# Layer 3 of a decoder: maxima of both half arrays issued together, projections split by GpSimd

## The edit

Batch 0 keeps its way of splitting q and k. For batches 1 to 3 ScalarE copies the projection, with bias, whole into the tile of the low parts; GpSimd then writes the high part from it and subtracts it in place, and TensorE takes the bank again after ScalarE's copy. A fill takes two banks and issues the matmuls and mask matmuls of both heads by turns. Values and outputs are made two tiles to a bank. The scaling of the layer norm goes from VectorE to ScalarE, with a shift that VectorE makes. GpSimd now follows the list too. Batch 0's second rotation is written into `ctx`. In phases with g = 1 and 2 the pieces of the next batch stand in another order, and at g = 2 SyncE sends the maxima of the next phase before its heads. The core of the diff:

```diff
@@ -1145,6 +1145,13 @@
 
 
 FILLS = fill_pieces()
+
+
+def split_by_pool(name):
+
+    return name[0] == "qk" and name[1] > 0
+
+
...
@@ -1162,13 +1169,13 @@
     def fills(G):
         side = []
         for n, (t, c, w, zs) in enumerate(FILLS):
-            side += [(("fill", G, n, p), len(zs) * w / 0.96 + 110) for p in range(2)]
+            side.append((("fill", G, n), 2 * (len(zs) * w / 0.96 + 110)))
             if n == EARLY + 2:
                 side.append((("mt", G, 0), 100))
         return side + [(("mf", G, 0), 100)]
 
     def values(b, c):
-        return [(("x", b, c, k), 700) for k in range(CT)] + [(("v", b, t), 500) for t in range(c * TPC, (c + 1) * TPC)]
+        return [(("x", b, c, k), 700) for k in range(CT)] + [(("v", b, tt), 900) for tt in range(c * TPC // 2, (c + 1) * TPC // 2)]
 
     def rotated(b, c):
...
@@ -1208,16 +1216,16 @@
         if g == 0 and b > 0:
             extra, begin = output(b - 1, range(CHUNKS)), 0.22
         if g == 1 and b + 1 < B:
-            extra = rotated(b + 1, 0) + values(b + 1, 0) + rotated(b + 1, 1)
+            extra = rotated(b + 1, 0) + values(b + 1, 0)[0:CT] + rotated(b + 1, 1) + values(b + 1, 0)[CT:]
         if g == 2 and b + 1 < B:
-            extra = heads(b + 1, 0) + values(b + 1, 1)
+            extra = values(b + 1, 1)[0:CT] + heads(b + 1, 0) + values(b + 1, 1)[CT:]
         if g == 3 and b + 1 < B:
             extra = heads(b + 1, 1)
         if G == PHASES - 1:
             extra, begin = output(B - 1, range(CHUNKS - 1)), 0.55
         after = G * len(mine)
         side = merged(fills(G + 1) if G + 1 < PHASES else [], extra, begin)
-        weight = [4 * min(CHUNK, (c + 1) * CHUNK - j * P) / 1.2 + 600 for _, c, j in mine]
+        weight = [4 * min(CHUNK, (c + 1) * CHUNK - j * P) / 1.2 + 400 for _, c, j in mine]
         spent, put = 0.0, 0
         for i, (_, c, j) in enumerate(mine):
...
@@ -1438,10 +1462,12 @@
                         load_maxima(0, c)
                     for G in range(PHASES):
                         b, g = divmod(G, GROUPS)
-                        if G + 2 < PHASES:
+                        if G + 2 < PHASES and g != 2:
                             load_heads(G + 2)
                         if G + 1 < PHASES:
                             load_maxima(G + 1, 0)
+                        if G + 2 < PHASES and g == 2:
+                            load_heads(G + 2)
                         if G == 0:
                             load_x(2)
...
@@ -1382,6 +1395,10 @@
 
                 return 16 * (b // XS_RING3 + (b % XS_RING3 > 0))
 
+            def rotated_at(b, c):
+
+                return ctx[:, 0:TPC, :] if (b, c) == (0, 1) else rope[:, :, :]
+
             def in_pairs(x):
...
@@ -1460,7 +1486,7 @@
                         i = at[name]
                         if i >= RING3:
                             before = slots[i - RING3]
-                            if before[0] in ("v", "mt"):
+                            if before[0] in ("v", "mt") or split_by_pool(before):
                                 pe.wait_ge(act_read, by_act[before])
                             else:
                                 pe.wait_ge(dve_read, by_dve[before])
...
-                        ps = take(("v", b, t))
-                        pe.wait_ge(dve_read, by_dve["x", b, t // TPC, CT - 1])
-                        for k in range(CT):
-                            last = mm3(nc, ps[:, 0:C], [z[:, k, t % TPC * P:(t % TPC + 1) * P] for z in xT],
-                                       [z[:, k, 2 * C:3 * C] for z in W], k == 0, k == CT - 1)
+                    def project_v(b, tt):
+                        ps = take(("v", b, tt))
+                        pe.wait_ge(dve_read, by_dve["x", b, 2 * tt // TPC, CT - 1])
+                        for i in range(2):
+                            t = (2 * tt + i) % TPC
+                            for k in range(CT):
+                                last = mm3(nc, ps[:, i * C:(i + 1) * C], [z[:, k, t * P:(t + 1) * P] for z in xT],
+                                           [z[:, k, 2 * C:3 * C] for z in W], i == 0 and k == 0, i == 1 and k == CT - 1)
                         last.then_inc(slot_ps, 1)
 
                     def project_qk(b, m, c):
@@ -1497,28 +1525,29 @@
                                        [z[:, k, c * CHUNK:(c + 1) * CHUNK] for z in rT], k == 0, k == CT - 1)
                         last.then_inc(slot_ps, 1)
 
-                    half_of_last = [1]
-
-                    def fill(G, n, p):
+                    def fill(G, n):
                         t, c, wd, zs = FILLS[n]
-                        ps = take(("fill", G, n, p))
+                        ps = [take(("fill", G, n, p)) for p in range(2)]
                         if n == 0:
                             pe.wait_ge(heads_in[G % RING3], heads_ready(G))
                         diag = c == t // TPC
-                        rows = slice(HALF * p, HALF * p + 3 * D3)
                         for i, z in enumerate(zs):
-                            last = nc.tensor.matmul(ps[:, i * wd:(i + 1) * wd], qs[G % RING3][rows, z, t * P:(t + 1) * P],
-                                                    ks[G % RING3][rows, z, c * CHUNK:c * CHUNK + wd],
-                                                    start=(i == 0), stop=(not diag and i == len(zs) - 1))
+                            for p in range(2):
+                                rows = slice(HALF * p, HALF * p + 3 * D3)
+                                last = nc.tensor.matmul(ps[p][:, i * wd:(i + 1) * wd], qs[G % RING3][rows, z, t * P:(t + 1) * P],
+                                                        ks[G % RING3][rows, z, c * CHUNK:c * CHUNK + wd],
+                                                        start=(i == 0), stop=(not diag and i == len(zs) - 1))
+                                if not diag and i == len(zs) - 1:
+                                    last.then_inc(slot_ps, 1)
                         if diag:
-                            part = ps[:, 0:len(zs) * wd].rearrange("p (z w) -> p z w", w=wd)
-                            rows = slice(HALF * p, HALF * (p + 1))
                             for half in range(2):
-                                turned = int(half != p)
-                                last = nc.tensor.matmul(part[:, :, wd - P + HALF * half:wd], identb[rows, turned, :],
-                                                        w["maskb"][rows, turned, 0:len(zs), HALF * half:P], start=False, stop=(half == 1))
-                        last.then_inc(slot_ps, 1)
-                        half_of_last[0] = p
+                                for p in range(2):
+                                    rows, turned = slice(HALF * p, HALF * (p + 1)), int(half != p)
+                                    part = ps[p][:, 0:len(zs) * wd].rearrange("p (z w) -> p z w", w=wd)[:, :, wd - P + HALF * half:wd]
+                                    last = nc.tensor.matmul(part, identb[rows, turned, :], w["maskb"][rows, turned, 0:len(zs), HALF * half:P],
+                                                            start=False, stop=(half == 1))
+                                    if half == 1:
+                                        last.then_inc(slot_ps, 1)
 
...
                             rows = slice(HALF * p, HALF * p + 3 * D3 + 1)
                             last = nc.tensor.matmul(psS[z][:, p, 0:wd], ks[G % RING3][rows, z, j * P:(j + 1) * P],
                                                     qs[G % RING3][rows, z, lo:lo + wd], start=True, stop=not diag)
                         if diag:
                             for half in range(2):
-                                for p in both:
+                                for p in range(2):
                                     rows, turned = slice(HALF * p, HALF * (p + 1)), int(half != p)
                                     last = nc.tensor.matmul(psS[z][:, p, 0:HALF * (half + 1)], identb[rows, turned, :],
                                                             w["maskTb"][rows, turned, 0:HALF * (half + 1)], start=False, stop=(half == 1))
...
@@ -1618,13 +1648,20 @@
                         act.wait_ge(slot_ps, at["qk", later, 2 * CT - 1, CHUNKS - 1] + 1)
                         high(("ct", b, c, k), rT[0][:, k, c * CHUNK:(c + 1) * CHUNK])
 
-                    def v_out(b, t):
-                        name = ("v", b, t)
-                        if b >= 2 and t == 0:
+                    def v_out(b, tt):
+                        name = ("v", b, tt)
+                        if b >= 2 and tt == 0:
                             act.wait_ge(o_ps, (b - 1) * GROUPS * QUADS)
                         act.wait_ge(slot_ps, at[name] + 1)
-                        nc.scalar.activation(V[b % 2][:, t, 0:H3 * V3].rearrange("p (h d) -> p h d", h=H3)[:, :, 0:D3], bank[at[name] % RING3][:, 0:C].rearrange("p (h d) -> p h d", h=H3),
```

(128 more changed lines are left out.)

69 lines of the change are left out of this document (28 added, 41 removed).

## What the kernel has to compute

```python
q_in = _apply_rope(xh, sin, cos).reshape(B, S, E)      # B=4, S=1024, E=256, 16 heads of 16
k_in = q_in
v_in = x
q = (q_in @ Wq.T + bq).reshape(B, S, H, D)
k = (k_in @ Wk.T + bk).reshape(B, S, H, D)
v = (v_in @ Wv.T + bv).reshape(B, S, H, D)
scores = jnp.einsum('bqhd,bkhd->bhqk', q, k) * scale
scores = jnp.where(causal[None, None], scores, jnp.asarray(-jnp.inf, dtype=scores.dtype))
attn = jax.nn.softmax(scores, axis=-1)
ctx = jnp.einsum('bhqk,bkhd->bqhd', attn, v).reshape(B, S, E)
attn_out = ctx @ out_proj_w.T + out_proj_b
x1 = _layer_norm(x + attn_out, ln1_w, ln1_b)
# then a gate, the best two of eight experts, and two more layer norms
```

## Baseline

| | us |
|---|---|
| median of 3 timed runs | 2331.3 |
| lowest and highest | 2323.08, 2334.91 |
| the profiled execution, its own time | 2322.79 |
| its span, first to last instruction | 2321.0 |
| TensorE busy | 2079.0 (90%) |
| VectorE busy | 1484.5 (64%) |
| ScalarE busy | 1128.0 (49%) |
| GpSimd busy | 346.2 (15%) |
| mean granted TensorE clock | 0.924 |

### One profiled run, no edit

The page is one execution under the profiler, slowest core; times in us unless marked ns, Lnnn a source line. Parts: engine busy times, 40 slices in busy tenths (PEclk is TensorE's granted clock), DMA queues, the critical chain, the costliest instruction groups (busy, mean ns, idle before and its releaser), DMA issues. The chain is left out here.

```text
span 2321.0 us, 36752 instructions
## 1 busy us (share of the span) xinstructions
PE 2079.0 (90%) x13428; PEld 1581.2 (68%) x13428; DVE 1484.5 (64%) x3256; ACT 1128.0 (49%) x2012; POOL 346.2 (15%) x454
## 2 busy tenths in 40 slices
PE   8899869999999999999728999999999998399888
PEld 6788737888888888888615455555555554277777
DVE  1567646777767677676525665865865774377777
ACT  0344427867768677786412555554554556100000
POOL 0222200000000000000102110302210020233334
PEclk9899978999999999999956999998998999698888
DMA  4111030000000000000031311223122220211110
GB/s 141 55 49 43 28 102 10 10 8 12 19 1 19 1 19 10 1 10 1 32 86 29 73 25 32 43 52 55 29 47 47 37 47 1 97 46 46 54 54 18
DMA packets 71379, 86.54 MB, mean 37 GB/s; under 512 B 15209, under 2 KB 62385, under 8 KB 70961
## 3 DMA queue, kind: packets, MB, share of 16 engines
q1 hardware_dynamic: 70080, 83.64, 14.5%
q10 hardware_dynamic: 1136, 0.73, 0.1%
HBM read 42.12 MB, written 16.78 MB: 25 GB/s over the span
## 5 line engine op out<-in xcount | busy, mean ns | idle before, releaser
L1763 DVE TENSOR_REDUCE soft_mx<-soft_bank 128x1 f32<-128x512 f32 (+3 forms) x640 | 373.4, 629 | 153.9 <-PE soft_bank L1518 114.9
L1660 ACT ACTIVATE soft_pT<-soft_psS 128x1024 f32<-128x1024 f32 (+3 forms) x384 | 303.7, 811 | 182.9 <-PE soft_psS L1550 150.5
L1032 DVE TENSOR_TENSOR attn_pT<-attn_ring,attn_pT 128x512 fp32r<-128x512 f32 (+1 forms) x320 | 218.4, 683 | 134.2 <-ACT attn_pT L962 134.1
L1510 PE MATMUL soft_bank<-keep_ks,soft_qs 48*128 48x512 f32 (+3 forms) x768 | 240.1, 438 | 38.5 <-DMA keep_ks<-soft_qk 18.7
L962 ACT ACTIVATE attn_pT<-attn_ring 128x512 fp32r<-128x512 f32 (+1 forms) x320 | 193.9, 606 | 135.9 <-PE attn_ring L910 68.9
L1010 DVE TENSOR_REDUCE attn_nmax<-attn_psS 128x1 f32<-128x616 f32 x256 | 203.5, 795 | 56.3 <-PE attn_psS L83 54.5
L1544 PE MATMUL soft_psS<-soft_qs,keep_ks 49*128 49x512 f32 (+3 forms) x768 | 212.8, 423 | 22.5 <-DMA soft_qs<-soft_mT 14.5
L1510 PEld LDWEIGHTS soft_bank<-keep_ks,soft_qs 48*128 48x128 f32 x768 | 111.7, 197 | 160.2 <-DVE soft_mx L1763 80.1
L952 ACT ACTIVATE attn_prob<-attn_prob,attn_rinv 128x616 f32<-128x616 f32 x256 | 203.7, 831 | 0.0
L943 ACT ACTIVATE attn_prob<-attn_psS,attn_nmax 128x616 f32<-128x616 f32 x256 | 199.9, 785 | 5.6 <-DVE attn_nmax L1010 5.1
L910 PE MATMUL attn_ring<-keep_ident,attn_prob 128*128 128x128 f32 (+1 forms) x1280 | 191.2, 272 | 1.0 <-DVE attn_pT L1032 0.6
(11 more groups left out here) (286 smaller groups left out, 4563.3 us busy)
## 6 DMA issues: line engine op xcount, KB each, us to landing
soft_qs<-soft_qk SPq DMA_DIRECT2D x192, 64.0 KB, 2.3
keep_ks<-soft_qk SPq DMA_DIRECT2D x192, 64.0 KB, 2.4
x_layer<-attn_xn SPq DMA_DIRECT2D x12, 512.0 KB, 2.9
keep_xs<-x_layer SPq DMA_DIRECT2D x5, 1024.0 KB, 6.2
keep_x1s<-x_attended SPq DMA_DIRECT2D x5, 1024.0 KB, 5.4
keep_xns<-x_layer SPq DMA_DIRECT2D x5, 1024.0 KB, 7.8
fold_x_all<-in_x SPq DMA_DIRECT2D x4, 1024.0 KB, 13.4
keep_xT<-in_xT SPq DMA_DIRECT2D x4, 1024.0 KB, 6.4
```

The source lines that it names most:

```text
L1032: nc.vector.tensor_tensor(pT[1][0:rows, g % PT_RING, :], ring[at["p", u, j] % RING][0:rows, :], pT[0][0:rows, g % PT_RING, :].bitcast(F32) ...
L1510: last = nc.tensor.matmul(ps[:, i * wd:(i + 1) * wd], qs[G % RING3][rows, z, t * P:(t + 1) * P], ks[G % RING3][rows, z, c * CHUNK:c * CHUN ...
L1660: nc.scalar.activation(pT[:, (2 * u + z) % 4, :, 0:wd], psS[z][:, :, 0:wd], ACT.Exp, scale=SCALE3).then_inc(exp_done, 1)
L1763: nc.vector.tensor_reduce(heads, bank[at[name] % RING3][:, 0:len(zs) * wd].rearrange("p (z w) -> p z w", w=wd), X, ALU.max).then_inc(dve_r ...
```

## On the chip

The edit cost 0.99% of the run time.

The changed kernel takes 2352.34 us (median of 4 runs, 2348.38 to 2354.65) against 2328.96 us for the kernel before (4 runs, 2323.08 to 2334.91). The ratio is 1.0099, with a 95% interval from 1.0068 to 1.0129: about 1% slower, where 2292 us was forecast.

The account below looks back on a forecast made before the run. The prediction took TensorE to bound the stage, busy 48 of 50 us. It summed 2331 - 55 (pairing, masks, rotation) + 18 (late heads) = 2294 us, likeliest 2292, with 2250 to 2325 us in 8 of 10 cases.

Parts of the forecast that it names:

- TensorE bounds the stage, work off VectorE helps little: Attention stage: TensorE busy 48 of 50 us, VectorE 30, so work moved off VectorE shortens little by itself.
- Pairing brings the fills to the rate of the scores: Fills of two heads issued by turns overlap like scores: 42.7 + 11.0 = 54 us; with masks and rotation, rather 55.
- the way to the other side: Paired fills wait for VectorE's maxima, late heads cost 10 us a batch, ScalarE waits for GpSimd: near 2345 us; slower 0.10.
- Late heads: At g = 2, heads loaded at 51 us, wanted by next fills at 45: 6 us stall in three batches, near 18.
- Batch 0's rotation: Batch 0's second rotation no longer waits for transposes; with the pairing of mask matmuls, 10 us for both.

## Looking back

### Why the prediction was wrong

I forecast 2292 us, 37 to 39 us below the kernel before; it became 2352.34 us, 23 us above. The main cause of the slowdown is that the next batch's q and k projections come later in the list at g = 2, so that their 24 DMAs are not done when the next phase's fills want them: TensorE waited 27.2 us in three places. With that one line of the list put back the waits fell to 6.3 us and the kernel took 2324.1 us, a ratio of 0.9937 (0.99 to 0.9975) to the kernel before, against 1.0099 (1.0068 to 1.0129) for the whole change. Without the pairing the same line took the ratio from 1.0136 (1.0053 to 1.022) to 0.997 (0.9931 to 1.0008). Why the rest did not outweigh it is the second half, and the larger part of the miss: the paired fills, which were to gain 55 us, gained nothing.

- **TensorE bounds the stage, work off VectorE helps little.** Held, as far as it went. VectorE's busy time fell from 1484.5 to 1451.2 us. With the splits given back to VectorE alone the ratio was 1.007 (1.0033 to 1.0107), not apart from the change, but the waits for maxima were 77.9 instead of 68.1 us. I read a VectorE at 30 of 50 us as one that never delays TensorE, and that is not so: an engine with 40% idle time still takes 0.68 us for each bank, and a claim that needs two banks at once waits for it.
- **Pairing brings the fills to the rate of the scores, 54 us, with masks and start 55 in the sum.** This is the step that failed. The fills' busy time did fall, by 57.3 us for 512 and 17.5 us for 384 columns (157.7 to 100.4, 47.0 to 29.5), more than I forecast; TensorE's as a whole fell by only 36.1 us. The time did not follow. Pairs need two of the three banks free before their first matmul, and waits for VectorE's maxima rose from 8.8 to 68.1 us. With the pairing alone the kernel took 2339.18 us, ratio 1.003 (0.9996 to 1.0064). With one bank at a time in the changed kernel these waits were 4.6 us and TensorE's busy time was 56.7 us higher (42.8 us where both kernels had the heads first, at nearly one clock), for a ratio of 1.0029 (0.999 to 1.0067). I had named this as the way to the other side, with a small chance, and had put none of it into the sum. Part of the warning was there: a fill lasted as long as a score, so its busy time showed what it shared with its neighbours, not what it would save.
- **Late heads: a stall of about 6 us in three batches, 18 us.** The mechanism was right. The waits were longer, 27.2 us, the longest 9.4 us. One such load began at 1383.8 us, its last DMAs were issued until 1399.6, and the fill ran at 1401.5, 8.8 us after TensorE had run dry. In the profiled executions with late heads and with heads first the spans differ by 20.3 us and the waits for heads by 20.9 us; the medians, 2352.34 and 2324.1 us, lie 28 us apart. GpSimd's part of it is small; with VectorE splitting, 22.8 us of waits for heads remained.
- **SyncE's new order was not in the sum at all.** I saw that at g = 2 the maxima now go ahead of the heads and gave it no price. Before, scores waited 14.5 us for maxima that stood behind a 16 us load of heads, and I gave that row no weight. With only this order changed the kernel before took 2316.91 us, ratio 0.9896 (0.9844 to 0.9947), the largest gain of any part that ran alone.
- **Batch 0's rotation.** The first fill began at 1214.4 instead of 1219.3 us. In the seven kernels with the new rotation it began between 1214.4 and 1218.9 us, in the four without between 1217.8 and 1220.8, so it is worth some 3 us of the 10 that I had counted with the masks.

What the sum could not hold is the clock. In the kernel before, on one chip, executions ran from 2321.58 us at a mean granted clock of 0.926 to 2362.05 us at 0.903, about 18 us for each 0.01. The changed kernel had 0.906 to 0.909 in its four executions, the kernel before 0.924 in its profiled one. Executions at the same clock, to three digits, compare like this:

| kernels compared | clock | us | difference |
|---|---|---|---|
| the change, the kernel before | 0.907 | 2351.88, 2354.62 and 2354.8 | -3 |
| heads first again, the change | 0.909 | 2334.52, 2348.38 | -14 |
| one bank at a time, the change | 0.909 | 2337.06, 2348.38 | -11 |
| splits by VectorE, the change | 0.909 | 2355.97, 2348.38 | +8 |
| SyncE's order alone, the kernel before | 0.920 | 2316.91, 2329.35 to 2333.14 | -12 to -16 |
| the pairing alone, the kernel before | 0.915 | 2337.8 and 2340.56, 2336.78 to 2341.55 | 0 |

Some pairs are from different chips; at 0.915 the kernel before took 2336.78 to 2341.55 us on all of three.

So at one clock the whole change is no slower than the kernel before: late heads and SyncE's order about cancel, and the pairs add nothing. The 23 us by which it was slower go together with the lower clock. A kernel's own stalls may be what lowers its clock, so this does not clear the late heads; with the heads first the clock was 0.909 to 0.920. What lowered it is not shown.

The Trainium skill, TensorE: Matmul & The Clock Gate, in the section on packing small matmuls, says that matmuls in different row groups of the array run concurrently; the fall of the fills' busy time from 157.7 to 100.4 us agrees. The Trainium skill, TensorEngine Tiling (Array Packing), has under its performance considerations the sentence "Tiling speeds up TensorE but not PSUM evacuation"; the trace agrees, as VectorE's read of a bank of 512 columns took 683 ns before and 685 ns after. The rate of these reads is not what made TensorE wait, though: with the same reads and one bank at a time the waits were 4.6 instead of 68.1 us.

What stays open: what lowers the clock; and what GpSimd's and ScalarE's new work and two tiles to a bank are worth together. The changed kernel without the pairing and with the heads first has the ratio 0.997 (0.9931 to 1.0008), the kernel before with SyncE's order alone 0.9896 (0.9844 to 0.9947). The intervals overlap, and with fills that take one bank at a time but stand in pairs in the list, the heads first and all these parts in place, the kernel took 2314.54 us, ratio 0.9875 (0.9824 to 0.9926). So no cost of these parts is shown, and no run had one of them alone but for the split.

### What to carry to other kernels

When a list sets the order, price the place of whatever feeds a long queue of DMAs: add up when it is ready, how long the queue takes, and when the reader comes, and look also at what now stands behind it in the queue. When matmuls are issued in pairs, count the buffers: a pair that claims two of three banks has one left to hide the reader behind, and the overlap comes back as waiting even where the reader has 40% idle time. Busy time of overlapping matmuls that falls is no gain until the idle time ahead of them has been added. And before a difference of 1% is put down to an edit, compare executions at the same granted clock: here 0.01 of it went with 18 us.

### What the runs showed of the hardware

The clock granted to TensorE from 1300 to 1900 us, which lies in the attention of layer 3 in every kernel, was 0.95 of 2.4 GHz in the kernel before, 0.98 with SyncE's order alone, 0.93 with the pairing alone and 0.90 in the changed kernel; it was 0.90 with the heads first too, where the stalls for heads were mostly gone, and 0.89 with one bank at a time:

```profile
1300.00:1900.00 600.00, 559.03 (x4739) 315.93 (x4737) 400.71 (x766) 312.95 (x448) 102.70 (x116) 0.95 0.24 42
...
1300.00:1900.00 600.00, 509.06 (x4548) 271.53 (x4544) 352.56 (x676) 307.44 (x442) 142.94 (x152) 0.90 0.22 39
```

So the stalls for heads are not all that lowers it; what does was not isolated. Executions of one kernel also differ by it: the kernel with SyncE's order alone ran at a mean clock of 0.932 over the launch in 2293.88 us and at 0.915 in 2324.78 us.

On GpSimd a copy of 128x512 took 0.61 us and a subtraction of that size 1.27 us; I had taken 1.2 us for each from an addition of twice the size. GpSimd was busy for 142.9 us of 730 in the stage, and its part in the 27.2 us of waits for heads was 4.4 us.
